# One-pass softplus, input products in thirds and output products on GpSimd in the first image

### What does this kernel compute?

```python
dt = softplus(dts + dt_projs_bias)                 # B, K, D, L
def step(h, inp):                                   # along L, for each of N = 16 states
    dtt, ut, bt, ct = inp
    dA = jnp.exp(dtt[..., None] * A)
    h = h * dA + (dtt * ut)[..., None] * bt[:, :, None, :]
    y = jnp.einsum('bkdn,bkn->bkd', h, ct)
    return (h, y)
ys = ys + Ds * u
y = _cross_merge(ys, H, W)                          # two directions run over the transposed image
x = x + gelu(layernorm_over_channels(y))
t = t + attention(_ln_t(t));  t = t + experts(_ln_t(t))
```

### Which lines change?

The step sizes are made by one ScalarE activation (Softplus) in place of Relu, Abs, Exp, Identity and Ln with three VectorE passes between. In the first image the B row and its input products go in three parts of 342, 341 and 341 columns, VectorE makes no output products, and GpSimd makes them on full tiles. TensorE sums h as it lies and the sums are turned once, after the second direction, through VectorE and back into PSUM. Loops over images and experts are written out, the first step sizes take pairs of PSUM banks, and the table that spreads the expert pieces over the slots is another.

```diff
-        ROW_N, DT_N, SUM_N, FOLD_N = 7, 9, 5, 2
+        ROW_N, DT_N, SUM_N, FOLD_N = 6, 8, 4, 2
+        THIRDS, HALVES = ((0, 342), (342, 683), (683, L)), ((0, HALF), (HALF, L))
-            if n == N - 1 or rows_at(b, k, n) is not None or sums_at(b, k, n) is not None:
+            if is_int(b, 0) or n == N - 1 or rows_at(b, k, n) is not None or sums_at(b, k, n) is not None:
                 return 0
-            return 2 if is_int(b, 0) or k * N + n >= SIDE else 1
+            return 2 if k * N + n >= SIDE else 1
 # ScalarE
-                act.activation(dt[:, k % 2, j, part], banks(bank), ACT.Relu, bias=bias)
-                act.activation(tmp[:, j, part], banks(bank), ACT.Abs, bias=bias).then_inc(dt_read, 1)
-                act.activation(tmp[:, j, :], tmp[:, j, :], ACT.Exp, scale=-1.0).then_inc(sp_exp, 1)
-                act.activation(tmp[:, j, :], tmp[:, j, :], ACT.Identity, bias=one_c[:, 0:1]).then_inc(sp_one, 1)
-                act.activation(tmp[:, j, :], tmp[:, j, :], ACT.Ln).then_inc(sp_ln, 1)
+            def step_sizes(b, k, j, s, bank, count=1):
+                use = dt_use(b * K + k, j, s)
+                act.wait_ge(dt_full, use + count)
+                act.activation(dt[:, k % 2, j, s * HALF:(s + count) * HALF], banks(bank, count), ACT.Softplus,
+                               bias=ch[:, j, DTB + k:DTB + k + 1]).then_inc(dt_read, count)
...
+                if n - DT_N in range(CT) and is_int(b, 0):
+                    step_sizes(*after, n - DT_N, 1, PO)          # part 0 in the window before
+                elif n - DT_N in range(CT) and k == 0:
+                    step_sizes(*after, n - DT_N, 0, PH + 1)
+                    step_sizes(*after, n - DT_N, 1, PY + 1)
 # VectorE
-                dve.tensor_tensor(d, d, tmp[:, j, :], ALU.add).then_inc(sp_add, 1)
-                dve.scalar_tensor_tensor(out=d, in0=tmp[:, j, :], scalar=1.0, in1=d, op0=ALU.subtract, op1=ALU.subtract
-                                         ).then_inc(sp_corr, 1)
-                dve.tensor_tensor(d, tmp[:, j, :], d, ALU.subtract).then_inc(dt_done, 1)
-                dve.tensor_tensor(half(dbu[:, n % 2], s), half(dtu, s), tiles(banks(RB)), ALU.mult).then_inc(row_free, 1)
+                dve.tensor_tensor(dbu[:, n % 2, :, a:z], dtu[:, :, a:z], tiles(banks(RB)[:, 0:z - a], z - a), ALU.mult
+                                  ).then_inc(row_free, 1)
+                if first and k == TURN and n == 0:
+                    tensor_sums(True)
+                if first and new_rows is not None:
+                    split_half(*after, new_rows)
+                elif first and not last:
+                    inputs(b, k, n + 1, 1)
                 outputs(b, k, n)
                 scan(b, k, n, 2)
...
+                    if first:
+                        inputs(b, k, n + 1, 2)
 # TensorE
-                        mm = pe.matmul(banks(PH + j * NH + s), ident[:],
-                                       by_rows(h[:, j, :], k)[:, s * (HH // NH):(s + 1) * (HH // NH), :],
-                                       start=False, stop=last)
+                    mm = pe.matmul(banks(PH + j * NH + s), ident[:], h[:, j, s * HALF:(s + 1) * HALF],
+                                   start=False, stop=last)
+                    if k == TURN and n == 0:
+                        start_sum(True)
+                        b_half(0, k, n + 1, 2)
+                        sum_tile(k, n, 0)
+                    else:
+                        sum_tile(k, n, 0)
+                        b_half(0, k, n + 1, 2)
+                    sum_tile(k, n, 1)
 # every engine
-            with act.Fori(1, NB - 1) as b:
+            for b in range(1, NB):
                 beside(b)
-            beside(NB - 1)
```

More of the change, by code:

```diff
@@ L216, in build @@
         T_PAIR, PIECES = T_GATE + 2, 2 * CT - 1
-        PACE = (0, 5, 5, 5, 10, 10, 12, 14, 15, 18, 19, 20, 23, 24, 25, 26, 28, 29,
[7 rows of a table removed]
+        PACE = (0, 5, 5, 5, 10, 10, 12, 14, 16, 18, 19, 22, 23, 24, 26, 27, 28, 30,
[7 rows of a table added]
         E_B = NE * NH
@@ L231, in half, with tiles @@
             return ap[:, :, s * HALF:(s + 1) * HALF]
-        def tiles(ap):
-            return ap.unsqueeze(1).broadcast_to([P, CT, HALF])
+        def tiles(ap, width=HALF):
+            return ap.unsqueeze(1).broadcast_to([P, CT, width])
         def kv_part(m, part):
@@ L252, in following, with columns @@
             return None if is_int(b, NB - 1) else (b + 1, 0)
+        def columns(b):
+            return THIRDS if is_int(b, 0) else HALVES
         def b_use(kk, n, s):
-            first = 3 * (n - 1) + 2 * s if n else s - NH
-            return kk * USES + (FIRST_USES + first)
+            if isinstance(kk, int) and kk < K:
+                return first_uses["b", kk, n, s]
+            return kk * USES + (LATER_USES + (3 * (n - 1) + 2 * s + NH if n else s))
         def x_use(kk, n):
-            return kk * USES + (FIRST_USES + 3 * n + 1)
+            if isinstance(kk, int) and kk < K:
+                return first_uses["x", kk, n]
+            return kk * USES + (LATER_USES + (3 * n + 1 + NH))
         def dt_use(kk, j, s):
@@ L282, in halves, with count_first_uses @@
         def halves(b, k, n):
-            if n == N - 1 or rows_at(b, k, n) is not None or sums_at(b, k, n) is not None:
+            if is_int(b, 0) or n == N - 1 or rows_at(b, k, n) is not None or sums_at(b, k, n) is not None:
                 return 0
-            return 2 if is_int(b, 0) or k * N + n >= SIDE else 1
+            return 2 if k * N + n >= SIDE else 1
+        def count_first_uses():
+            order = [("sums", 0), ("sums", 1), ("rows", 0), ("rows", 1), ("b", 0, 0, 0), ("b", 0, 0, 1), ("b", 0, 0, 2)]
+            for k in range(K):
+                for n in range(N - 1):
+                    order.append(("b", k, n + 1, 0))
+                    if rows_at(0, k, n) is not None or sums_at(0, k, n) is not None:
+                        order.append(("x", k, n))
+                    order += [("b", k, n + 1, 1), ("b", k, n + 1, 2)]
+                if k + 1 < K:
+                    order += [("b", k + 1, 0, s) for s in range(3)]
+            return {use: i for i, use in enumerate(order)}
+        first_uses = count_first_uses()
+        LATER_USES = len(first_uses) - K * USES
         def pieces(m, part):
@@ L307, in steps_at @@
                         m = k * N + DT_N + j
-                        c = next(c for c in range(pieces(m, 0)[0], PACE[-1]) if c % PIECES == 0)
-                        at[c], at[c + 2] = (k, j, 0), (k, j, 1)
+                        at[next(c for c in range(pieces(m, 0)[0], PACE[-1]) if c % PIECES == 0 and c not in at)] = (k, j)
             return at
@@ L319, in turned_rows @@
             return ap.rearrange("p (h w) -> p w h", w=WW)
-        def by_rows(ap, k):
-            return ap.rearrange("p (w h) -> p h w", w=WW) if k >= TURN else rows(ap)
         @block.sync
@@ L353, in experts @@
             def experts(b):
-                with sp.Fori(0, NE) as e:
+                for e in range(NE):
                     for chunk in range(NH):
@@ L459, in _ @@
                     image_loads(0, k, n)
-            with sp.Fori(1, NB - 1) as b:
+            for b in range(1, NB):
                 beside(b)
-            beside(NB - 1)
             attention_weights(NB - 1)
@@ L514, in _ @@
                     if k * N + n == K * N - 1:
-                        pool.wait_ge(acc_out, SUM_PE)
+                        pool.wait_ge(acc_out, 2 * SUM_PE)
                     total(0, k, n, SUM_PE, CT)
@@ L528, in image @@
                         total(b, k, n, 2, 1)
-            with pool.Fori(1, NB - 1) as b:
+            for b in range(1, NB):
                 image(b)
-            image(NB - 1)
         @block.scalar
@@ L610, in decay @@
                 if n == 0:
-                    act.wait_ge(dt_done, kk * CT + (j + 1))
+                    act.wait_ge(dt_read, dt_use(kk, j, NH - 1) + 1)
                 act.wait_ge(scan_done, (kk * N + n) * CT + (CT + j))
@@ L637, in first_window @@
                 after = following(b, k)
-                if k == TURN - 1 and n - 1 in range(2 * CT):
-                    turn_image(b, n - 1)
+                if k == TURN - 1 and n in range(2 * CT):
+                    turn_image(b, n)
                 if not after:
@@ L645, in first_window @@
                     split_last(*after)
-                if n - DT_N in range(CT) and (k == 0 or is_int(b, 0)):
-                    step_half(*after, n - DT_N, 0, PO if is_int(b, 0) else PH + 1)
+                if n - DT_N in range(CT) and is_int(b, 0):
+                    step_sizes(*after, n - DT_N, 0, PO)
             def second_window(b, k, n):
@@ L661, in second_window @@
                     return
[L662 to L668, removed]
+                if n - DT_N in range(CT) and is_int(b, 0):
+                    step_sizes(*after, n - DT_N, 1, PO)
+                elif n - DT_N in range(CT) and k == 0:
```

(152 more changed lines are left out.)

28 lines of the change are left out of this document (2 added, 26 removed), and 14 rows, old and new, of the table PACE.

### Where does the old version spend its time?

One profiled execution on the slowest core, in us unless ns is written; L12 is line 12 of the kernel. 1 busy time (PEld: TensorE's weight loads), 2 busy tenths in 40 slices (PEclk: granted clock), 3 DMA queues, 4 the chain that ended last, 5 costly groups with the idle time before them and its releaser, 6 DMA issues.

```text
span 4751.2 us, 30122 instructions
## 1 busy us (share of the span) xinstructions
PE 3624.8 (76%) x8923; PEld 1646.1 (35%) x9046; DVE 3548.5 (75%) x2224; ACT 2190.4 (46%) x2324; POOL 3041.7 (64%) x1423
## 2 busy tenths in 40 slices
PE   4656566647689888856698888666798888789999
PEld 1212221214433333324333333235333333444444
DVE  5898988889888888889789788988788897210000
ACT  3444242435456565645475655544575755211111
POOL 1566655568788978778789888787789788000000
PEclk7777767668799999978799999877799999889999
DMA  2111111111122223211123222201122222002222
GB/s 67 45 40 41 41 35 40 45 41 36 47 89 91 98 80 107 82 42 33 61 96 99 83 91 96 80 32 51 64 96 95 89 95 88 13 34 79 73 73 73
DMA packets 79326, 316.51 MB, mean 67 GB/s; under 512 B 9116, under 2 KB 16172, under 8 KB 79160
## 3 DMA queue, kind: packets, MB, share of 16 engines
q1 hardware_dynamic: 79160, 314.53, 19.7%
HBM read 306.57 MB, written 7.93 MB: 66 GB/s over the span
## 4 chain that ended last, share of the span: by engine, by line
PE 35%; DVE 24%; issue 18%; POOL 11%; ACT 11%; another core or an unknown queue 1%; DVEq 0%; DMA 0%; POOLq 0%; ACTq 0%; SPq 0%
DVE h L969 11%; PE ps L1467 10%; PE ps L1485 8%; POOL h L492 6%; PE ps L1333 5%; POOL acc L508 5%; DVE dbu L955 5%; ACT ps L615 3%; PE ps L1221 2%; ACT L615 2%; PE ps L1386 2%; ACT hid L736 1%; DVE dt L935 1%; DVE h L980 1%; ACT L736 1%
## 5 line engine op out<-in xcount | busy, mean ns | idle before, releaser
L492 POOL TENSOR_TENSOR h<-h,cbc 128x512 f32<-128x512 f32 (+1 forms) x768 | 1537.6, 2006 | 735.3 <-DVE h L969 734.6
L969 DVE TENSOR_TENSOR_SCAN h<-ps,dbu 128x1024 f32<-128x1024 f32 x768 | 1755.5, 2286 | 257.5 <-ACT ps L615 203.6
L508 POOL TENSOR_TENSOR acc<-acc,h 128x1024 f32<-128x1024 f32 x620 | 1470.1, 2384 | 258.8 <-DVE h L980 197.2
L615 ACT ACTIVATE ps<-dt,ch 128x1024 f32<-128x1024 f32 x768 | 858.5, 1118 | 1603.1 <-DVE h L969 1600.6
L1485 PE MATMUL ps<-hid,ring 128*128 128x512 f32 x2304 | 1088.9, 615 | 34.3 <-DVE dbu L955 17.6
L1467 PE MATMUL ps<-xln,ring 128*128 128x512 f32 x2304 | 1060.8, 605 | 5.9 <-issue 1.9
L955 DVE TENSOR_TENSOR dbu<-dtu,ps 128x1536 f32<-128x1536 f32 x512 | 889.5, 1737 | 130.6 <-PE ps L1299 99.2
L1485 PEld LDWEIGHTS ps<-hid,ring 128*128 128x128 f32 x2304 | 450.4, 197 | 553.1 <-issue 520.8
L1467 PEld LDWEIGHTS ps<-xln,ring 128*128 128x128 f32 x2304 | 445.4, 195 | 518.4 <-issue 508.1
L1299 PE MATMUL ps<-bcs,sel 128*128 128x512 bf16 x415 | 178.7, 431 | 450.9 <-DVE h L980 213.9
L736 ACT ACTIVATE hid<-ps,b_sb 128x512 f32<-128x512 f32 x384 | 253.8, 686 | 463.6 <-PE ps L1467 461.5
(11 more groups left out here) (136 smaller groups left out, 2665.9 us busy)
## 6 DMA issues: line engine op xcount, KB each, us to landing
ring<-in_wpk SPq DMA_DIRECT2D x192, 768.0 KB, 4.3
cbc<-c_rows SPq DMA_DIRECT2D x256, 512.0 KB, 3.7
spare<-in_x SPq DMA_DIRECT2D x7, 1536.0 KB, 7.7
out<-x SPq DMA_DIRECT2D x4, 1536.0 KB, 6.3
ring<-qk_rows SPq DMA_DIRECT2D x4, 576.0 KB, 5.9
ring<-in_wqkv SPq DMA_DIRECT2D x4, 576.0 KB, 7.0
tmp<-in_gmat SPq DMA_DIRECT2D x4, 448.0 KB, 5.5
u<-in_x SPq DMA_DIRECT2D x1, 1536.0 KB, 8.3
```

The lines of the kernel that those rows point to most:

```text
L492: pool.tensor_tensor(h[:, j, first:], h[:, j, first:], cbc[:, n % 2, first:], ALU.mult).then_inc(hc_done, 1)
L508: pool.tensor_tensor(acc[:, j, :], so_far[:, j, :], h[:, j, :], ALU.add).then_inc(acc_done, count)
L615: act.activation(banks(DA, 2), dt[:, k % 2, j, :], ACT.Exp, scale=nega[:, j, n + k * N:n + k * N + 1]).then_inc(da_done, 1)
L969: dve.tensor_tensor_scan(rev(h[:, j, :], k), rev(banks(DA, 2), k), rev(dbu[:, n % 2, j, :], k), 0.0, ALU.mult, ALU.add).then_inc(scan_done, 1)
```

### How fast was the old version?

| what | us |
|---|---|
| median of 3 runs (lowest, highest) | 4745.51 (4743.41, 4747.12) |
| the profiled execution's own time | 4753.04 |
| its span | 4751.2 |
| busy: PE, DVE, ACT, POOL | 3624.8, 3548.5, 2190.4, 3041.7 |
| GpSimd sum of one tile, L508, mean of one in the first image | 2.358 |
| L942, last VectorE pass of the softplus, mean of one in the first image | 1.200 |
| table load of ScalarE, one | 1.283 |
| start of the first input product (L955) | 78.00 |
| scans on 1,024 elements, L969: number, busy | 768, 1755.5 |

### What did the forecast say?

VectorE was taken to pace the first image, three nearly full engines the later ones, TensorE the tail. From 4745 us, less 135 (first image), 20 (prologue) and 85 (later images), it predicted 4505 us, range 4410 to 4600.

### Did it help?

Change in run time: -4.7%.

The changed kernel takes 4522.82 us (median of 4, 4518.52 to 4524.65) beside 4745.93 us before (median of 4): a ratio of 0.953, 95% interval 0.951 to 0.955, 223 us less. The profiled execution's span is 4521.5 us.

What follows compares the result with a forecast made beforehand.

Steps and rivals of the forecast that it cites:

- 4.7 us a tile: First image and later images: the short softplus removes VectorE passes of 1.57, 1.92 and 1.20 us from each tile.
- 55%: Later images: share of the 155 us of VectorE softplus work expected to become saved time, 85 us, with three engines near full.
- idle of 100 us should shrink to some 70: First image: VectorE's idle shrinks; half of it waits for TensorE and ScalarE, and the split softplus brings table loads.
- 61 less 9 plus 56: First image, VectorE: 61 us of output products removed, 9 us added by input products in thirds, 56 us of softplus removed.
- The floor of 670 us: First image: VectorE's work was to fall from 780 busy us to about 670 us.
- 52 us net: First image: output products leave VectorE in 50 slots, 61 us, against 9 us more for input products in thirds.
- a scan each time: First image: splitting the softplus into two windows brings table loads of 1.28 us, each stalling a scan; no total given.
- the log passes: Prologue: old softplus passes that go away with six alternating TensorE and ScalarE steps of 3.4 us, about 20 us together.

### Why the prediction came out near the time, and where its steps missed

The forecast was 4505 us, and 4523 was measured. It had a saving of 20 us ahead of the first scan, 135 in the first image and 85 in the later ones; the traces show 23, 103 and 101.

**The main cause is the one-pass softplus.** With the old softplus put back and all else changed the kernel took 4736 us, so 213 of the 223 us hang on it: 14 ahead of the first scan, 55 in the first image and 143 in the later ones. Beside the old softplus the rest of the change gains 9 us ahead of the first scan and 48 in the first image and loses 42 in the later ones. The short softplus was not tried alone in the kernel before, so these shares hold for this order of taking the change apart.

**Which engine.** The forecast priced the softplus by VectorE's passes (4.7 us a tile) and named ScalarE's passes without a figure. VectorE's part held: three such passes put back on VectorE alone cost 152 us, 90 of their 173 us in the later images, 52% where the forecast counted 55%. ScalarE's part was not small: four passes put back on ScalarE alone, with four table loads more in the whole kernel and no reader, cost 105 us for 205 us of work, though ScalarE is busy for only 44% of the span. A scan waits for its decay, and a decay for the scan before it, so what stands ahead of a decay on ScalarE can delay the next scan: with these passes the scans' waits for their decays rose from 184 to 277 us. The two parts overlap: 152 and 105 add up to more than 213, so their shares can't be added.

**The later images, 85 forecast, 101 measured.** The share of 55% was near for the VectorE passes, but the sum came near by luck, since one miss had its opposite: the whole softplus was worth 143, where the forecast had 85 for both engines, and the schedule around it (moved slots, another spread of the expert pieces) cost 42 beside the old softplus, where the forecast had nothing. The old softplus ran there in slots laid out for the short one, and which part of the schedule costs the 42 was not tried.

**The first image, 135 forecast, 103 measured.** This is the step that failed: "idle of 100 us should shrink to some 70". It was to give 30 us and gave 6 (104 to 98). The work taken off VectorE was counted rightly, 61 less 9 plus 56, 108 us: added up by instruction its work fell from 824 to 716 us. Busy time, which counts instructions that overlap once, fell by 97 (798 to 701). (The floor of 670 us had been taken from a stretch that ended at 960 us; the image ends at 984.) Four things stand behind the idle time.

- The output products were counted at 52 us net. With them back on VectorE, the input products in two parts and the row split in its old place, the kernel took 4552 us, so the three together brought 29. GpSimd, at 9.8 us of work in slots of 10.5, did not set the slot by itself, as forecast, but TensorE sums each state behind GpSimd's product and the third broadcast row stands behind that sum in TensorE's order. In the changed kernel, TensorE and then VectorE in a plain slot:

```profile
210.83 3.78 PE L1301 MATMUL ps<-h,ident 128*128 128x512 f32 x4 [2.04 <-POOL h L502]
214.40 0.49 PE L1267 MATMUL ps<-bcs,sel 128*128 128x341 bf16 x1
```

```profile
211.96 2.29 DVE L933 TENSOR_TENSOR_SCAN h<-ps,dbu 128x1024 f32<-128x1024 f32 x1
214.93 1.22 DVE L918 TENSOR_TENSOR dbu<-dtu,ps 128x1023 f32<-128x1023 f32 x1 [0.68 <-PE ps L1267]
```

  The sum starts 2.04 us late, on GpSimd, and VectorE then stands for 0.68 us. Measured from first scan to first scan, plain slots take 10.5 to 11.4 us, in turns, and not 10.5 each. TensorE's clock has a part in it. Before this sum TensorE had stood for 2.89 us, run for 0.32 and stood for 2.04, and the clock granted from 210.83 to 214.40 was 0.50, the level of 1.2 GHz. Another such sum, of four records too, took 1.88 us at 166.03, right behind other matmuls and at a granted 1.00, the level of 2.4 GHz. By an estimate from these two, the row would have been there before VectorE's scan ended at 214.25 had the sum run at the higher level; no run tried it.

- The table loads were named, as stalls of "a scan each time", but got no figure in the sum. A slot that makes step sizes in the first image takes 12.9 to 13.9 us against 10.5 to 11.4; there are twelve, some 30 us above plain slots in all. ScalarE in one of them:

```profile
156.19 1.12 ACT L608 ACTIVATE ps<-dt,ch 128x1024 f32<-128x1024 f32 x1 [4.03 <-DVE h L933]
157.34 1.05 ACT L588 ACTIVATE bcs<-tmp 64x1024 bf16<-64x1024 f32 x1
158.41 1.28 ACT L598 ACT_TABLE_LOAD   x1
159.71 0.69 ACT L598 ACTIVATE dt<-ps,ch 128x512 f32<-128x512 f32 x1
160.41 1.28 ACT L608 ACT_TABLE_LOAD   x1
161.70 1.12 ACT L608 ACTIVATE ps<-dt,ch 128x1024 f32<-128x1024 f32 x1
162.84 1.28 ACT L598 ACT_TABLE_LOAD   x1
164.14 0.69 ACT L598 ACTIVATE dt<-ps,ch 128x512 f32<-128x512 f32 x1
164.84 1.28 ACT L608 ACT_TABLE_LOAD   x1
166.40 1.12 ACT L608 ACTIVATE ps<-dt,ch 128x1024 f32<-128x1024 f32 x1 [0.28 <-DVE h L933]
```

  From 157.34 to 166.12 ScalarE never stands: two halves of 0.69 us cost four loads of 1.28. The trace blames the broadcast row, since TensorE waits in the second step matmul ahead of it. Issuing that matmul behind the second part of the row took 14 us from the row's wait and gave 15 us to the decay's, and the time stayed at 4521 us. In that kernel's same slot ScalarE works from 158.53 to 168.45 without a stop, and the third scan starts at 168.99: ScalarE's length alone would hold the slot nearly as long. But the loads don't explain it alone. With the old softplus back, the first two of these slots in each direction hold no table load and still took 13.3 us; there TensorE's step matmul waits for ScalarE ahead of the row. So two limits lie close together, and what the loads by themselves cost in these slots stays open.

- Turning the sums was counted as 5 us of cost, and that held: the slot with the turn takes 15.4 us, the same slot of the last direction 10.6. What the forecast left out is a gain. Summing h as it lies made TensorE's sum shorter in the directions that had read it turned, from 113 us of busy time in each of the last two to 88 and 92, where the first two took 85 and 90 before: the whole directions of the first image took 219, 212, 234 and 237 us before and 206, 200, 213 and 210 with the output products on VectorE again but the sums straight. The first two fell by 13 and 12, the last two by 21 and 27. The 24 us beyond are put down to the straight sums by this comparison alone; no run took that part away by itself.

- The new place of the row split, between the second and the third scan, added 20 us of waiting for ScalarE in eight places, against 1 before. The run with the output products back on VectorE undid this too, so these 20 us lie inside the difference between 52 and 29.

**Ahead of the first scan, 20 forecast, 23 measured.** The forecast took away the steps in which TensorE and ScalarE took turns, and the log passes. Of the 23 us, 14 are the softplus; 9 were gained with the old softplus too, where the step matmuls have pairs of banks and wait for fewer reads.

**Loops.** They were counted as nothing. Written out in the kernel before, they gave 4 us of 4748.

### What carries over to other kernels?

Where an engine works in a chain with another, as a decay between two scans, its length between links counts and not its share of the span: here, with ScalarE busy for 44%, passes put on it cost half their length, and table loads nine tenths of theirs. Price a change by what stands in each in-order queue ahead of the link, on every engine that it touches, and not by the busiest engine alone; and when work leaves the busiest engine, carry its idle time over unchanged until a row says which wait goes away. A schedule spread around one version of a step is part of that step: with the old softplus the new one lost 42 us in the later images.

### What did the runs show of the hardware?

**A table load cost no more than its 1.28 us.** The load ends at 159.69 and the next activation starts at 159.71 us (lines above); in 401 of the changed kernel's 435 loads the next activation starts 0.01 or 0.02 us behind the load. Between two kernels with the same added passes on ScalarE, 87 loads less made 100 us less, 1.15 us each. The Trainium skill, page "ScalarE: Activation LUTs", section "What ACT_TABLE_LOAD costs", gives the same 1283 ns and adds about 1380 ns of drain to each switch, 2.66 us together. The load's length agrees; the drain doesn't show here, and the measurement decides.

**A VectorE pass with two SBUF inputs and a GpSimd operation take turns.** The first VectorE pass of the old softplus (L929) runs 48 times in the kernel before. Where no GpSimd operation runs it takes 1.21 to 1.23 us (18 times), where it starts first 1.19 or 1.20 (15 times), and where it starts during a GpSimd operation 2.28 to 3.38 (15 times). In the kernel before:

```profile
1437.84 1.20 DVE L935 SCALAR_TENSOR_TENSOR dt<-tmp,dt 128x1024 f32<-128x1024 f32 x1
1438.00 2.16 POOL L492 TENSOR_TENSOR h<-h,cbc 128x512 f32<-128x512 f32 x1 [1.47 <-DVE h L969]
1438.95 2.29 DVE L929 TENSOR_TENSOR dt<-dt,tmp 128x1024 f32<-128x1024 f32 x1
...
1451.91 1.27 POOL L492 TENSOR_TENSOR h<-h,cbc 128x512 f32<-128x512 f32 x1
1452.27 2.28 DVE L969 TENSOR_TENSOR_SCAN h<-ps,dbu 128x1024 f32<-128x1024 f32 x1
```

Beside a scan, which has one input in PSUM, the GpSimd product takes 1.27 us. Started behind one pass it takes 2.16, and the next pass, started behind it, 2.29. So each pass that leaves VectorE also frees GpSimd: with three passes a tile put on VectorE in the changed kernel, GpSimd was busy for 841 us in the second image against 823.5. The Trainium skill, page "GPSIMD Engine Reference", section "Specifications", says that GpSimd shares its SBUF interfaces with VectorE and contends with instructions that have two SBUF inputs; the trace agrees.

**The chain's "issue" share was no reserve here.** It was 18% with loops and 11% without in the kernel before, for 4 us.
